# One-hots of the sources with the four chunks innermost, compared as packed 16-bit operands

## The chip, the core and the metric

The kernel runs on one core of a Trainium2 chip. The metric is device time in microseconds of that core, the median over runs; a profile is one further execution, taken by the hardware profiler.

## What is computed

A graph of 3125 nodes with 256 features and 53125 edges (25000 drawn, their reverses, and a loop for each node, sorted by destination) goes through two layers. Each layer adds a graph convolution and a linear attention to its input, then a mixture of experts. The first layer's convolution is the part that this change touches:

```python
def gin_conv(x, src, dst, eps, W1, ln_g, ln_b, W2):
    agg = jax.ops.segment_sum(x[src], dst, num_segments=n)
    h = (1.0 + eps) * x + agg
    h = jax.nn.relu(layer_norm(h @ W1, ln_g, ln_b))
    return h @ W2
```

The sum over edges is done as a product with the adjacency matrix, whose element (s, d) counts the edges from s to d. That matrix is used four times (down, up and the two convolutions of the second layer), so the kernel builds it once, in a stage of its own, and stores it and its transpose to memory.

## The kernel before

The 3125 nodes are 25 tiles (TILES) of 125 rows (ROWS). `build_adjacency` makes the matrix one tile of 125 destinations after the other; a tile is five windows (WPT) of 25 destinations (WIN), called w0 to w4 below. As the edges are sorted by destination, those of a window lie in a few consecutive chunks of 128 edges (CH). A table that an earlier stage has filled says with which chunk each window begins. Four chunks (FIXED) are always taken, and further ones by a loop whose count is read from the table; with this input it runs once.

An edge's source node is split into `low`, its place in its tile of 125, and the number of the tile; the latter and the destination make up `key`. For each chunk VectorE writes two one-hot matrices with 128 edges as rows: `one_s` (125 columns, a one where `low` equals the column) and `one_k` (625 columns, a one where the key, less the window's first key, equals the column's). TensorE multiplies them, one_s as the stationary weights and one_k as the moving operand in pieces of 500 and 125 columns, and sums the chunks of a window in PSUM. ScalarE copies a finished window from PSUM into the tile.

What each engine does, in its own order:
- VectorE, per window (L1201 to L1218): load the first chunk's number (`value_load`, L1203); for the extra chunk `more_s` and `more_k` (L1206, L1208); wait until the matmuls of the window before last are done (L1211); compare all four `one_s` in one instruction over 128x500 elements (L1212), with f16 column numbers against f32 `low`; wait for the window's key operation of ScalarE (L1215); compare the four `one_k` (L1217), each of which releases TensorE.
- ScalarE, per window (`window`, L1230): when TensorE has done the window, copy its two PSUM banks into the tile (L1236, 500 and 125 columns), which lets TensorE go on (`win_read`); then `keys` (L1224) for the window three further on: load that window's first chunk number (L1226) and write `key_here`, four keys less the window's first key (L1227). In between it copies the turned tile out of PSUM (L1250, L1262) and the sums of the down matmuls (L1258).
- TensorE, per tile (`tile`, L1336 on): w0 of this tile; 24 transposes of the tile before (`turn`, L1321); w1; w2; 25 matmuls of the tile before with the projected features (`down`, L1328); one last transpose (L1334); w3; w4. Before w0 it waits until ScalarE has emptied all windows of the tile before (L1308, `win_read`); before the others, all but the last one.
- SyncE stores the tile and its transpose; GpSimd adds the parts of the down sums.

The one-hot buffers and the PSUM banks are double, so VectorE can be two windows ahead of TensorE. The loops of TensorE and ScalarE take tiles 1 to 24 in pairs of an odd and an even one.

Of the kernel before, what the change touches and what calls it, by code (L numbers as in the profile page):

```python
# [18 lines left out]
BF16 = mybir.dt.bfloat16  # L19
F16 = mybir.dt.float16  # L20
I32 = mybir.dt.int32
ALU = mybir.AluOpType
ACT = mybir.ActivationFunctionType
# [6 lines left out]
ROWS = 125  # L30
# [10 lines left out]
WPT = ROWS // WIN  # L41
CH = 128
CHUNKS = -(-EDGES // CH)
CHUNKS_PAD = CHUNKS + 4
FIXED = 4
# [39 lines left out]
class Memory:  # L85
# [7 lines left out]
    def sb(self, name, shape, dt=F32):  # L93
        return self.stack.enter_context(self.nc.sbuf_tensor(f"{self.stage}_{name}", list(shape), dt))
# [96 lines left out]
def two_by_two(eng, count, body):  # L191

    with eng.Fori(0, count // 2) as i:
        body(i * 2, 0, i)
        body(i * 2 + 1, 1, i)
    body(count - 1, 0, count // 2)
# [790 lines left out]
class Edges:  # L987


    def __init__(self, nc, stack, banks):  # L990
        def sb(name, shape, dt=F32):
            return stack.enter_context(nc.sbuf_tensor("edges_" + name, list(shape), dt))

        self.nc = nc
        self.src_i, self.dst_i = sb("src_i", (CH, CHUNKS_PAD), I32), sb("dst_i", (CH, CHUNKS_PAD), I32)
        self.dst_rows_i = sb("dst_rows_i", (128, CHUNK_ROWS), I32)
        self.src_f, self.dst_f = sb("src_f", (CH, CHUNKS_PAD)), sb("dst_f", (CH, CHUNKS_PAD))
        self.dst_rows, self.hi = sb("dst_rows", (128, 4, CH)), sb("hi", (CH, CHUNKS_PAD))
        self.low_all = sb("low", (CH, CHUNKS + FIXED + MORE_MAX))
        self.key_all = sb("key", (CH, CHUNKS + FIXED + MORE_MAX))  # L1000
        self.low, self.key = self.low_all[:, 0:CHUNKS_PAD], self.key_all[:, 0:CHUNKS_PAD]
        self.hi_i, self.off = sb("hi_i", (CH, CHUNKS_PAD), I32), sb("off", (CH, CHUNKS_PAD))
        self.least, self.most = sb("least", (128, 4)), sb("most", (128, 4))
        self.win_first, self.most_chunks = sb("win_first", (128, WINS)), sb("most_chunks", (1, 1))
        self.chunk_no = sb("chunk_no", (128, 4))
        self.rank_up, self.rank_down = sb("rank_up", (128, 4)), sb("rank_down", (128, 4))
        self.here, self.here2 = sb("here", (128, 4, WINS)), sb("here2", (128, 4, WINS))
        self.span, self.span_all = sb("span", (128, 2, 4, WINS)), sb("span_all", (128, 2, 4, WINS))
        self.ends, self.row = sb("ends", (1, 2, WINS)), sb("row", (1, 2, WINS))
        self.table = sb("table", (1, WINS + 4), I32)  # L1010
        self.key_row = sb("key_row", (CH, TILES * WIN), F16)
        self.win_key, self.win_neg = sb("win_key", (CH, WINS)), sb("win_neg", (CH, WINS + 3))
        self.e_in, self.made, self.span_ready, self.spread = banks.zero[25:29]

# [5 lines left out]
    def numbers(self):  # L1020
        p = self.nc.gpsimd
        p.iota(self.key_row[:], [[1, TILES], [TILES, WIN]], base=0, channel_multiplier=0,
               allow_small_or_imprecise_dtypes=True)
        p.iota(self.win_first[:], [[WIN, WINS]], base=0, channel_multiplier=0, allow_small_or_imprecise_dtypes=True)
        p.iota(self.win_key[:], [[WIN * TILES, WINS]], base=0, channel_multiplier=0,
               allow_small_or_imprecise_dtypes=True)
        p.iota(self.win_neg[:], [[-WIN * TILES, WINS + 3]], base=0, channel_multiplier=0,
               allow_small_or_imprecise_dtypes=True)
        p.iota(self.chunk_no[:], [[1, 4]], base=0, channel_multiplier=4,
               allow_small_or_imprecise_dtypes=True).then_inc(self.made, 1)  # L1030
# [79 lines left out]
def build_adjacency(nc, K, D):  # L1110
# [5 lines left out]
    with ExitStack() as st:  # L1116
        m = Memory(nc, st, "adj", K.banks)
        E = K.edges
        low_all, key_all, key_row, win_key, table = E.low_all, E.key_all, E.key_row, E.win_key, E.table
        one_s = [m.sb(f"one_s{i}", (CH, FIXED, ROWS), BF16) for i in range(2)]  # L1120
        one_k = [m.sb(f"one_k{i}", (CH, FIXED, TILES * WIN), BF16) for i in range(2)]
        more_s = [m.sb(f"more_s{i}", (CH, ROWS), BF16) for i in range(2)]
        more_k = [m.sb(f"more_k{i}", (CH, TILES * WIN), BF16) for i in range(2)]
        key_here = [m.sb(f"key_here{w}", (CH, FIXED)) for w in range(WPT)]
        adj = [m.sb(f"tile{i}", (ROWS, TILES, ROWS), BF16) for i in range(2)]
        adj_t = [m.sb(f"tile_t{i}", (ROWS, NODES), BF16) for i in range(2)]
        ps_w = [[m.ps(f"ps_w{i}{j}") for j in range(2)] for i in range(2)]
# [67 lines left out]
        @block.vector  # L1195
        def _(dve):
            v = nc.vector
            more = dve.value_load(table[:, WINS + 3:WINS + 4], min_val=1, max_val=MORE_MAX)

            def tile(t, b, i):  # L1200
                for w in range(WPT):  # L1201
                    win, half = t * WPT + w, (b * WPT + w) % 2
                    first = dve.value_load(table[:, bass.ds(win, 1)], min_val=0, max_val=CHUNKS)  # L1203
                    with dve.Fori(0, more) as n:
                        dve.wait_ge(more_used[half], (i * WPT + (b * WPT + w) // 2) * more + n + 1 + START)
                        v.tensor_scalar(more_s[half][:], K.number_row[:, 0:ROWS],  # L1206
                                        low_all[:, bass.ds(first + n + FIXED, 1)], None, ALU.is_equal)
                        v.tensor_scalar(more_k[half][:], key_row[:], win_key[:, bass.ds(win, 1)],  # L1208
                                        key_all[:, bass.ds(first + n + FIXED, 1)], ALU.add,
                                        ALU.is_equal).then_inc(more_ready[half], 1)  # L1210
                    dve.wait_ge(win_done, win + 1 + START)  # L1211
                    v.tensor_tensor(one_s[half][:], K.number_row[:, None, 0:ROWS].to_broadcast((CH, FIXED, ROWS)),  # L1212
                                    low_all[:, bass.ds(first, FIXED)][:, :, None].to_broadcast((CH, FIXED, ROWS)),
                                    ALU.is_equal)
                    dve.wait_ge(keyed, win + 1 + START)  # L1215
                    for j in range(FIXED):
                        v.tensor_scalar(one_k[half][:, j, :], key_row[:], key_here[w][:, j:j + 1], None,  # L1217
                                        ALU.is_equal).then_inc(one_ready, 1)  # L1218

            two_by_two(dve, TILES, tile)  # L1220

        @block.scalar
        def _(act):
            def keys(t, w):  # L1224
                win = t * WPT + w
                first = act.value_load(table[:, bass.ds(win, 1)], min_val=0, max_val=CHUNKS)  # L1226
                nc.scalar.activation(key_here[w][:], key_all[:, bass.ds(first, FIXED)], ACT.Identity,  # L1227
                                     bias=E.win_neg[:, bass.ds(win, 1)]).then_inc(keyed, 1)

# [46 lines left out]
            for w in range(3):  # L1276
                keys(0, w)
# [11 lines left out]
        def _(pe):  # L1289
# [5 lines left out]
            def add(banks, ones, keys, start, stop):  # L1295
                for bank, (a, z) in enumerate(SPLIT):
                    last = nc.tensor.matmul(banks[bank][0:ROWS, 0:z - a], ones, keys[:, a:z],  # L1297
                                            start=start, stop=stop)
                return last

            def window(t, b, i, w):
                win, half = t * WPT + w, (b * WPT + w) % 2

                def fixed(j, start, stop):
                    pe.wait_ge(one_ready, win * FIXED + j + 1 + START)
                    return add(ps_w[w % 2], one_s[half][:, j, :], one_k[half][:, j, :], start, stop)

                pe.wait_ge(win_read, (win if w == 0 else win - 1) + START)  # L1308
                fixed(0, True, False)
                with pe.Fori(0, more) as n:  # L1310
                    pe.wait_ge(more_ready[half], (i * WPT + (b * WPT + w) // 2) * more + n + 1 + START)
                    add(ps_w[w % 2], more_s[half][:], more_k[half][:], False, False).then_inc(more_used[half], 1)
                for j in range(1, FIXED - 1):
                    fixed(j, False, False)
                fixed(FIXED - 1, False, True).then_inc(win_done, 1)
# [1746 lines left out]
```

## Time and profile before

| | us |
|---|---|
| median of three runs (2312.91 to 2314.59) | 2313.09 |
| span of the profiled execution | 2312.3 |
| of it before the adjacency stage | 135 |
| adjacency stage, to its last evictions | 135 to 446 |
| TensorE busy, whole span | 1990.5 |
| VectorE busy, whole span | 1457.7 |
| VectorE busy, 135 to 446 | 290.8 |
| ScalarE busy, 135 to 446 | 199.6 |

Busy time is that of the engine itself; the work of its sequencer (register arithmetic, loads of registers, waits) is not counted. A row in order of time has its start from the span's beginning and its duration; neighbours of one kind are merged, with their count behind an x, and square brackets hold the idle time of the engine before it and what ended that. A row by line has count, busy time, mean duration in ns and idle time. A label that names who ended a wait is the event that came last before the start, which need not be the one that was waited for.

### The profile page before, as it was taken

The numbers are of one execution on the slowest core, as the hardware profiler recorded it, in microseconds if no ns is written. First come the engines' busy times: TensorE is split into PE (matmuls) and PEld (weight loads), VectorE is DVE, ScalarE is ACT, GpSimd is POOL, SyncE is SP. The second block draws the span as 40 slices with busy tenths as digits, with TensorE's granted clock in tenths as the row PEclk, the third lists the DMA queues.
The fourth block names the chain that finished last, engine by engine and source line by source line (L and its number), as shares of the span: only waits on it lengthen the run. The fifth ranks groups of instructions, "written<-read, shape, count | busy, mean of one in ns | idle before, by whom it ended". The sixth has DMA issues, their size and how long they took to land. (4 is left out here: it accounts for less than half of the span.)

```text
span 2312.3 us, 41614 instructions
## 1 busy us (share of the span) xinstructions
PE 1990.5 (86%) x12047; PEld 1624.9 (70%) x12047; DVE 1457.7 (63%) x3635; ACT 1046.2 (45%) x1950; POOL 557.0 (24%) x613
## 2 busy tenths in 40 slices
PE   5979989798886659995997998689999965999998
PEld 3557767566533449995556776478888855999998
DVE  4779999788625565554656222499999656444443
ACT  3546666455404516663541442266666411333332
POOL 1101111266505615552400000000000001454443
PEclk9989999887896569997999998889999957999999
DMA  3023444500295102224202443012211092643232
GB/s 83 0 75 124 134 135 135 149 1 1 62 231 178 41 25 66 70 70 111 48 0 61 124 135 87 6 55 54 68 54 54 0 326 67 164 81 77 46 49 34
DMA packets 90654, 189.74 MB, mean 82 GB/s; under 512 B 14121, under 2 KB 58432, under 8 KB 90570
## 3 DMA queue, kind: packets, MB, share of 16 engines
q1 hardware_dynamic: 72906, 157.31, 23.5%
q0 software_dynamic: 17664, 31.47, 6.5%
q8 instruction: 33, 0.54, 0.1%
q14 instruction: 51, 0.42, 0.1%
HBM read 124.22 MB, written 64.52 MB: 82 GB/s over the span
## 5 line engine op out<-in xcount | busy, mean ns | idle before, releaser
L2310 PEld LDWEIGHTS experts_ps_h<-experts_xt,experts_up 128*128 128x128 f32 x2944 | 351.2, 194 | 10.3 <-issue 3.3
L2310 PE MATMUL experts_ps_h<-experts_xt,experts_up 128*128 128x128 f32 x2944 | 352.4, 277 | 3.0 <-DVE experts_xt L2432 1.8
L2937 PE MATMUL gat_ps_o<-Y,gat_prob_t 125*125 125x256 f32 x1250 | 273.9, 379 | 0.0
L2937 PEld LDWEIGHTS gat_ps_o<-Y,gat_prob_t 125*125 125x125 f32 x1250 | 232.7, 188 | 33.8
L2322 PE MATMUL experts_ps_o<-experts_down,experts_hid 128*128 128x256 f32 x960 | 226.7, 379 | 0.0
L2370 ACT ACTIVATE experts_down<-down 128x1024 f32 (+1 forms) x120 | 138.8, 1157 | 175.6 <-DVE experts_out L2420 77.1
L1297 PE MATMUL adj_ps_w<-adj_one_k,adj_one_s 128*125 128x500 bf16 x1000 | 175.0, 304 | 38.6 <-DVE adj_one_k L1217 32.4
L2402 DVE COPY experts_up<-up 128x1024 f32 (+1 forms) x184 | 123.5, 701 | 111.2 <-issue 68.8
L2322 PEld LDWEIGHTS experts_ps_o<-experts_down,experts_hid 128*128 128x128 f32 x960 | 173.2, 190 | 18.7
L2269 POOL DMA_INDIRECT experts_rows<-expert_rows,slot_src x120 | 120.3, 1003 | 165.4 <-POOLq L2037 89.2
L1217 DVE TENSOR_SCALAR adj_one_k<-edges_key_row,adj_key_here 128x625 bf16<-128x625 f16 x500 | 158.8, 380 | 0.2 <-ACT adj_key_here L1227 0.2
L1297 PEld LDWEIGHTS adj_ps_w<-adj_one_k,adj_one_s 128*125 128x125 bf16 x1000 | 98.6, 138 | 83.8 <-DVE adj_one_k L1217 37.4
L2614 PE MATMUL gcn_ps<-Yp,gcn_wide 125*125 125x512 f32 x625 | 147.3, 398 | 3.9 <-ACT gcn_wide L2604 3.9
L2276 POOL DMA_INDIRECT out<-experts_out,slot_dst x64 | 103.2, 1612 | 179.1 <-DVE experts_out L2425 93.2
L2614 PEld LDWEIGHTS gcn_ps<-Yp,gcn_wide 125*125 125x125 f32 x625 | 117.0, 187 | 34.1 <-issue 4.3
L2907 ACT ACTIVATE gat_prob_t<-gat_ps_t 125x500 f32<-125x500 f32 (+1 forms) x175 | 79.3, 564 | 120.9 <-PE gat_ps_t L2930 120.9
L2412 DVE TENSOR_TENSOR experts_hid<-experts_gate,experts_ps_h 128x512 f32<-128x512 f32 x64 | 44.0, 687 | 137.7 <-ACT experts_gate L2361 137.7
L1236 ACT ACTIVATE adj_tile<-adj_ps_w 125x500 bf16<-125x500 f32 x250 | 95.0, 435 | 64.7 <-PE adj_ps_w L1297 57.4
L2345 ACT ACTIVATE experts_xt<-experts_ps_t 128x256 f32<-128x256 f32 x64 | 24.6, 384 | 211.2 <-PE experts_ps_t L2299 211.2
L2604 ACT ACTIVATE gcn_wide<-QT 125x3125 fp32r<-125x3125 bf16 x25 | 70.4, 2821 | 76.7 <-PE gcn_ps L2614 71.0
L503 PE MATMUL front_ps_kv<-front_wkv,front_xt 128*125 128x512 f32 x200 | 98.5, 616 | 0.0
L1554 POOL MEMSET route_below<- 125x125 f32 x1 | 0.2, 203 | 392.4 <-POOLq L2751 392.4
(439 smaller groups left out, 3862.3 us busy)
## 6 DMA issues: line engine op xcount, KB each, us to landing
adjacency<-adj_tile SPq DMA_DIRECT2D x25, 683.6 KB
adjacency_t<-adj_tile_t SPq DMA_DIRECT2D x25, 683.6 KB
QT<-adjacency SPq DMA_DIRECT2D x25, 683.6 KB
cnt<-adjacency_t SPq DMA_DIRECT2D x25, 683.6 KB
up<-in_L_ffn_w SPq DMA_DIRECT2D x32, 512.0 KB
adj_in<-adjacency_t SPq DMA_DIRECT2D x13, 683.6 KB
QT<-adjacency_t SPq DMA_DIRECT2D x12, 683.6 KB
down<-in_L_ffn_w SPq DMA_DIRECT2D x16, 512.0 KB
```

The lines of the kernel that those rows point to most:

```text
L503: last = nc.tensor.matmul(ps_kv[u % 2][0:ROWS, :], xt[b][:, k, cols], wkv[:, k, :], start=(k == 0), stop=(k == KC - 1))
L1217: v.tensor_scalar(one_k[half][:, j, :], key_row[:], key_here[w][:, j:j + 1], None, ALU.is_equal).then_inc(one_ready, 1)
L1236: last = nc.scalar.activation(adj[b][:, a:z, w * WIN:(w + 1) * WIN], ps_w[w % 2][bank][0:ROWS, 0:(z - a) * WIN].rearrange("p (s d) -> p s ...
L1297: last = nc.tensor.matmul(banks[bank][0:ROWS, 0:z - a], ones, keys[:, a:z], start=start, stop=stop)
L2269: nc.gpsimd.indirect_dma_start(out=rows[t % 8][:], out_offset=None, in_=table, in_offset=bass.IndirectOffsetOnAxis(ap=K.slot_src[:, t:t + ...
L2276: nc.gpsimd.indirect_dma_start(out=sums[:], out_offset=bass.IndirectOffsetOnAxis(ap=K.slot_dst[:, t:t + 1], axis=0), in_=out[t % 4][:], in ...
L2310: last = nc.tensor.matmul(ps[:, h * 128:(h + 1) * 128], w[:, k * H + h * 128:k * H + (h + 1) * 128], xt[b][:, k, :], start=(k == 0), stop= ...
L2322: last = nc.tensor.matmul(ps_o[b][:, 0:C], hid[b][:, h * 128:(h + 1) * 128], downs[b][:, h * C:(h + 1) * C], start=(h == 0), stop=(h == HB ...
L2370: nc.scalar.activation(downs[r % 2][:], X.downs[:, bass.ds(place, 1), :].rearrange("p e w -> p (e w)"), ACT.Copy).then_inc(down_copied, 1)
L2402: last = nc.vector.tensor_copy(ups[r % 2][n][:], X.ups[n][:, bass.ds(place, 1), :].rearrange("p e w -> p (e w)"))
L2614: last = nc.tensor.matmul(ps[b][0:ROWS, :], wide[b][:, s * ROWS:(s + 1) * ROWS], K.Yp[:, s, :], start=(s == 0), stop=(s == TILES - 1))
L2937: last = nc.tensor.matmul(ps_o[b][0:ROWS, 0:C], prob_t[:, s * ROWS:(s + 1) * ROWS], K.Y[:, s, :], start=(s == 0), stop=(s == TILES - 1))
```

## The change

In the edge lists (`Edges`), a new table `number_wide` of 125x4 f16 numbers is written once on GpSimd, behind the one of the keys: each column number stands there four times in a row. `one_s` is laid out as columns by chunks instead of chunks by columns, so the four chunks of one column lie side by side. Before the key operation ScalarE copies the window's four `low` from the f32 list into `low_here`, an f16 tile of four columns, one per window of a tile. VectorE compares `number_wide` with `low_here`, both f16, into bf16, in one instruction of 128x500 as before; it now waits for ScalarE's key operation ahead of this comparison and not behind it. TensorE takes the weights of chunk j from `one_s` with a step of four elements. Nothing else differs.

```diff
+        self.number_wide = sb("number_wide", (CH, ROWS, FIXED), F16)
...
+        p.iota(self.number_wide[:], [[1, ROWS], [0, FIXED]], base=0, channel_multiplier=0,
+               allow_small_or_imprecise_dtypes=True)
...
-        one_s = [m.sb(f"one_s{i}", (CH, FIXED, ROWS), BF16) for i in range(2)]
+        one_s = [m.sb(f"one_s{i}", (CH, ROWS, FIXED), BF16) for i in range(2)]
...
+        low_here = [m.sb(f"low_here{w}", (CH, FIXED), F16) for w in range(WPT)]
...
                     dve.wait_ge(win_done, win + 1 + START)
-                    v.tensor_tensor(one_s[half][:], K.number_row[:, None, 0:ROWS].to_broadcast((CH, FIXED, ROWS)),
-                                    low_all[:, bass.ds(first, FIXED)][:, :, None].to_broadcast((CH, FIXED, ROWS)),
-                                    ALU.is_equal)
                     dve.wait_ge(keyed, win + 1 + START)
+                    v.tensor_tensor(one_s[half][:], E.number_wide[:],
+                                    low_here[w][:, None, :].to_broadcast((CH, ROWS, FIXED)), ALU.is_equal)
...
+                nc.scalar.activation(low_here[w][:], low_all[:, bass.ds(first, FIXED)], ACT.Copy)
                 nc.scalar.activation(key_here[w][:], key_all[:, bass.ds(first, FIXED)], ACT.Identity,
                                      bias=E.win_neg[:, bass.ds(win, 1)]).then_inc(keyed, 1)
...
-                    return add(ps_w[w % 2], one_s[half][:, j, :], one_k[half][:, j, :], start, stop)
+                    return add(ps_w[w % 2], one_s[half][:, :, j], one_k[half][:, j, :], start, stop)
```

## Rows read from the trace of the kernel before

**Rows 1.** Stretch and length, busy PE, PEld, DVE, ACT, POOL; clock; DMA, GB/s
```profile
285.00:335.00 50.00, 45.28 (x417) 35.02 (x416) 48.58 (x148) 34.19 (x86) 5.88 (x12) 1.00 0.39 125
```

**Rows 2.** TensorE in order of time, tiles 13 and 14: start, duration, line, operation
```profile
293.03 0.48 PE L1297 MATMUL adj_ps_w<-adj_one_k,adj_one_s 128*125 128x500 bf16 x2 [1.32 <-DVE adj_one_k L1217]
...
294.55 1.55 PE L1321 MATMUL adj_ps_t<-ident_b,adj_tile 125*125 125x125 bf16 x24
...
298.66 2.25 PE L1328 MATMUL adj_ps_d<-Y,adj_tile 125*125 125x193 bf16 x25
...
304.68 0.48 PE L1297 MATMUL adj_ps_w<-adj_one_k,adj_one_s 128*125 128x500 bf16 x2 [1.00 <-ACT adj_tile L1236]
...
306.19 1.55 PE L1321 MATMUL adj_ps_t<-ident_b,adj_tile 125*125 125x125 bf16 x24
...
307.58 0.43 PE L1297 MATMUL adj_ps_w<-adj_one_k,adj_one_s 128*125 128x500 bf16 x2
...
310.67 2.25 PE L1328 MATMUL adj_ps_d<-Y,adj_tile 125*125 125x193 bf16 x25
...
317.00 0.48 PE L1297 MATMUL adj_ps_w<-adj_one_k,adj_one_s 128*125 128x500 bf16 x2 [1.31 <-DVE adj_one_k L1217]
```

**Rows 3.** TensorE, turn and down of the first even tile and of the last
```profile
162.86 1.55 PE L1321 MATMUL adj_ps_t<-ident_b,adj_tile 125*125 125x125 bf16 x24
...
167.31 2.25 PE L1328 MATMUL adj_ps_d<-Y,adj_tile 125*125 125x193 bf16 x25
...
425.29 1.55 PE L1321 MATMUL adj_ps_t<-ident_b,adj_tile 125*125 125x125 bf16 x24
...
429.39 2.25 PE L1328 MATMUL adj_ps_d<-Y,adj_tile 125*125 125x193 bf16 x25
```

**Rows 4.** ScalarE in order of time around the ends of tiles 13 and 14
```profile
302.35 0.76 ACT L1236 ACTIVATE adj_tile<-adj_ps_w 125x500 bf16<-125x500 f32 x2 [0.82 <-PE adj_ps_w L1297]
303.59 0.30 ACT L1227 ACTIVATE adj_key_here<-edges_key,edges_win_neg 128x4 f32 x1 [0.48 <-issue]
303.79 0.75 ACT L1236 ACTIVATE adj_tile<-adj_ps_w 125x500 bf16<-125x500 f32 x2
...
314.37 0.76 ACT L1236 ACTIVATE adj_tile<-adj_ps_w 125x500 bf16<-125x500 f32 x2 [0.83 <-PE adj_ps_w L1297]
315.91 0.30 ACT L1227 ACTIVATE adj_key_here<-edges_key,edges_win_neg 128x4 f32 x1 [0.78 <-issue]
316.12 0.74 ACT L1236 ACTIVATE adj_tile<-adj_ps_w 125x500 bf16<-125x500 f32 x2
```

**Rows 5.** ScalarE sequencer, line 1226: min, median, max ns
```profile
L1226 ACTq TENSOR_LOAD <-edges_table x126: 274/332/1232, 134.1 to 434.8; - x126
```

**Rows 6.** VectorE by line: shapes, count, busy us, mean ns, idle before
```profile
L1212 DVE TENSOR_TENSOR adj_one_s<-number_row,edges_low 128x500 bf16<-128x500 f16 x125 | 83.5, 668 | 0.9 <-PE adj_ps_w L1297 0.9
...
L2790 DVE TENSOR_TENSOR cnt<-cnt,ident_b 125x125 bf16 x20 | 4.4, 221 | 0.0
...
L1099 DVE TENSOR_TENSOR edges_row<-edges_ends,edges_row 1x125 f32<-1x125 f32 x1 | 0.3, 277 | 0.1
```

**Rows 7.** VectorE in order of time, one window to the next
```profile
310.41 0.67 DVE L1212 TENSOR_TENSOR adj_one_s<-number_row,edges_low 128x500 bf16<-128x500 f16 x1
...
312.69 0.67 DVE L1212 TENSOR_TENSOR adj_one_s<-number_row,edges_low 128x500 bf16<-128x500 f16 x1
```

**Rows 8.** ScalarE by line in the stage, the eviction of 125 columns
```profile
L1236 ACT ACTIVATE adj_tile<-adj_ps_w 125x125 bf16<-125x125 f32 x125 | 33.7, 269 | 0.0
```

**Rows 9.** GpSimd in order of time in the first stage
```profile
10.06 1.06 POOL L1022 IOTA edges_key_row<- 128x625 f16 x1 [3.31 <-issue]
...
17.47 1.25 POOL L413 COPY XN<-front_xn 125x1280 f32<-125x1280 f32 x1 [5.65 <-DVE front_xn L345]
```

**Rows 10.** TensorE's weight loads by line
```profile
L2937 PEld LDWEIGHTS gat_ps_o<-Y,gat_prob_t 125*125 125x125 f32 x1250 | 232.7, 188 | 33.8
...
L1297 PEld LDWEIGHTS adj_ps_w<-adj_one_k,adj_one_s 128*125 128x125 bf16 x1000 | 98.6, 138 | 83.8 <-DVE adj_one_k L1217 37.4 <-issue 11.1 <-ACT adj_tile L1236 2.3
```

## The prediction

> **What bounds the kernel now.** The page's chain of work that ended last reaches back only through the expert stage at the end, so it says nothing here; I went to the adjacency stage by its time, 135 to 436 us, and read three views. First the busy time by stretches: VectorE (DVE) is busy 48.6 of 50 us, TensorE 45.3, ScalarE 34.2, at a granted clock of 1.00, which is TensorE's 2.4 GHz level [rows 1]. Read alone, this says that VectorE is the bound. Second, the order of TensorE's work over two tiles [rows 2]. Let w0 to w4 be the five windows of a tile. In tile 13 the turn matmuls start at 294.55, the down matmuls at 298.66: 4.11 us for 24 transposes and the windows w1 and w2. The transposes take 1.39 us (306.19 to 307.58 in tile 14), which leaves 2.72 for two windows, 1.36 us each, ten chunks without a hole. In tile 14 the same stretch takes 4.48: w2 waited 0.37 us for VectorE's one-hots. That is the only place in a tile where TensorE waits for VectorE, and only in even tiles. All odd tiles read 4.10 or 4.11. The twelve even tiles read 4.45 in the first and 4.10 in the last [rows 3]; of the ten between, eight are 0.28 to 0.38 us over 4.10 and two are 0.05 and 0.18 over it. The twelve excesses sum to 3.2 us. From the start of the down matmuls to the next tile's w0 it is 6.02 us in tile 13 and 6.33 in tile 14 [rows 2].
>
> Third, who ends that last piece. TensorE's w0 waits until ScalarE has emptied w4 of the tile before (L1308, its wait on win_read). The label at 317.00 names VectorE, but w0 needs only the first of its four key one-hots, and what ended just before is ScalarE's eviction of w4: 316.12 + 0.74 = 316.86, and w0 follows 0.14 later [rows 4]. In tile 13 it is 303.79 + 0.75 = 304.54, and w0 again 0.14 later. And w4's eviction starts where the key operation of w3 lets it: key at 303.59, eviction at 303.79; key at 315.91, eviction at 316.12. The matmuls of w4 were done earlier: one window of 1.36 us behind w3's eviction start (302.35 and 314.37) gives 303.71 and 315.73, so the key holds w4's eviction for 0.08 us in the odd tile and 0.39 in the even one. The key is late because its sequencer first loads the window's chunk number from the table, 0.27 to 1.23 us [rows 5]. So the tile's loop is TensorE, then ScalarE's key and eviction, then TensorE; VectorE runs beside it at nearly the same pace and adds 3.2 us in the whole stage.
>
> **VectorE's part.** The comparison for the four source one-hots, 128x500, takes 668 ns, 125 times [rows 6]. With 16-bit operands throughout, its nearest row is the 125x125 all-bf16 operation at 221 ns; the f32 one of 125 elements takes 277. From 277 and 668 the unpacked slope is 391 / 375 = 1.04 ns an element and the fixed part 147 ns; the packed row then has (221 - 147) / 125 = 0.59 ns an element, and 500 elements give 443 ns, or 407 at half the unpacked slope. I take 0.42 us: 0.25 us less a window, 31 us less VectorE work in the stage. One VectorE window is now 2.28 us [rows 7]; it becomes about 2.03, five in 10.15 us, against 11.65 and 12.32 us of a tile [rows 2]. VectorE can be at most two windows ahead, since one_s waits for the matmuls of the window before last. With the faster comparison that wait holds it until w0's matmuls are done, some 1.5 us into the tile; all of w2's one-hots are then ready within one VectorE window, at 3.5 us, and TensorE asks for the first of them behind w0, the turn and w1, at 1.5 + 1.4 + 1.4 = 4.3 us. So the holes in w2 go: **-3.2 us**, between 0 and -3.2, and I take it whole because 0.8 us are left over. No more can come of it, since TensorE waits for VectorE nowhere else. What is late next is the ScalarE key.
>
> **The copy on ScalarE.** Each window gets one more ScalarE operation of 128x4, ahead of the key, with an address of its own to compute. In front of w3's key it lies in the piece that ends the tile, in all 24 tiles that are followed by a turn, and since the key already holds the eviction (0.08 and 0.39 us), every ns of it counts. Its cost is not in the trace. From above: the key has the same shape and holds the engine 0.20 to 0.21 us (303.59 to 303.79, 315.91 to 316.12) [rows 4]. From below: 0, if it fits into the end of the table load; below nothing it can't be, it takes nothing away in ScalarE. The eviction of 125 columns, without a bias operand, takes 269 ns beside the key's 300 for 4 columns [rows 4, 8], so the copy should be clearly cheaper than the key; I take 0.12 us. 24 x 0.12 = **+2.9 us**, between 0 and 24 x 0.21 = +5.0. The Trainium skill, ScalarE: Activation LUTs, section What ACT_TABLE_LOAD costs, gives 186 ns plus 0.833 per element for an ACTIVATE with immediate operands, some 93 more per pointer operand, and an overlap of 93 between neighbours; by it the copy costs an estimated 0.10 us and the 24 of them 2.3. The trace agrees on the key (one pointer operand, 283 by the page, 300 here). The copies of w0, w1 and w2 lie earlier: ScalarE sits idle 0.83 us before w3's eviction [rows 4], which covers 3 x 0.12; without that cover they would cost as much again each. The copies of w4 come behind the eviction that w0 waits for.
>
> **The moved wait.** VectorE now waits for the key before one_s instead of before one_k. Queued behind it are one_s, the four one_k and the next window's more_s and more_k; TensorE waits for those. The key for a window is made three windows ahead (w3's key, at 315.91, serves w1 of the next tile, whose one_s can't start before w4's matmuls end at 315.73 in any case, while TensorE wants it only behind w0 and the turn, near 319.9), so it costs nothing; without that lead it would cost a key's 0.3 us a window. The new row of numbers on GpSimd is smaller than the 1.06 us one before it and lies in a 5.65 us idle stretch [rows 9]: nothing.
>
> **The weights.** TensorE now loads each source one-hot with its columns 8 bytes apart. Now a load of 125 columns takes 138 ns in the profile, the f32 ones, 4 bytes apart, 188 [rows 10]. In the stream 24 loads and matmuls of 125 columns take 1.39 us, 58 ns a pair [rows 2], so a load behind a 125-column matmul has no room: each ns more is paid, by one of the two loads of a chunk, 4 chunks x 5 windows x 25 tiles = 500 times (the other load hides behind a 500-column matmul). Bounds: 0 and, by the step from 2 to 4 bytes, 50 ns = 25 us; by the step taken three times, 75 us. Below nothing it can't be: no spacing is denser than the one there is. I take 0, nearest to the bf16 row, as the bytes per element stay the same and f32 differs in more than spacing. The Trainium skill, SBUF — State Buffer, section Door 1: The DMA port swizzle (its note on cachelines), says that an access at full rate needs two hits in each 16-byte line. Columns 8 bytes apart have exactly two, so by it the price is 0 too, but at the edge; no run here shows it.
>
> **The sum.** -3.2 + 2.9 = -0.3 us on the profiled 2312.3 us of span, beside which the median of the runs, 2313.09, has 0.8 us more. Behind the stage everything starts from its end, so I carry the difference over unchanged: **2312.8 us**. By the bounds of the stall and the copy: -3.2 to +5.0, 2309.9 to 2318.1.
>
> **The rivals.**
> A, the forecast: VectorE leaves the path, ScalarE's copy takes nearly all of it back. 0.72.
> B, slower: the weight load pays for its spacing, one mechanism, in 500 loads. It speaks for it that the load has no slack, against it that element size and count stay. At 50 ns: +25, 2338 us; it decides the sign from about 10 ns a load on (5 us). 0.16.
> C, the change doesn't do what it says: the comparison stays at 668 ns. Then VectorE keeps its pace, the copy only eats into w2's holes (0.24 of some 0.37 us in two tiles), and the time stays 2313. 0.06.
> D, faster: the busy share is right after all and the stage follows VectorE, so that all 31 us come out: 2282 us. For it speaks 97% busy; against it that the w0 of every tile starts 0.14 us behind ScalarE's eviction, not behind VectorE. 0.06.
>
> **The numbers.** About 0.2%, 4.6 us, is what a measurement of this kernel can tell from no change. A lies within it but for its upper end (0.02 slower); C lies within it; B is slower but for loads dearer by less than 10 ns (0.02); D is faster, with 0.02 of A for a table load that falls more luckily. Faster 0.08, same 0.76, slower 0.16. The range runs from 2309 to 2322: A with the bounds of its costs, C, and B up to some 18 ns a load; left out are D and the rest of B, under 0.2.
>
> **What would show it.** Right: one_s near 0.42 us; VectorE well under 97% busy, with idle time before one_s ended by the window's matmuls; turn to down at 4.10 in even tiles too; key to eviction in w3 about 0.12 us longer counted from the table load; the stage within 2 us of its old length. Wrong: a pair of window matmuls beyond 0.27 us (B), one_s still at 0.67 (C), or a piece from down to w0 that shrinks (D).

## The result, and the profile after

| | before | after |
|---|---|---|
| median of the runs, us | 2313.00 | 2334.76 (2333.25 to 2342.54) |
| ratio, 95% interval | | 1.0103 [1.0083, 1.0123] |
| span of the profiled execution, us | 2312.3 | 2332.7 |

(Four runs each; the median before is over the four that stand beside the changed kernel.) The kernel became slower by 21.8 us. Rival B came true, not the forecast. In the changed kernel the lines have moved by 3 to 5: the comparison is L1217, the key one-hots L1220, ScalarE's copy L1230, its key L1231, its eviction L1240, the window matmuls L1301, turn L1325, down L1332.

The busy time of the same 50 us as in [rows 1], in the same columns:

```profile
285.00:335.00 50.00, 45.11 (x386) 41.33 (x385) 41.47 (x137) 32.06 (x96) 3.43 (x12) 1.00 0.39 125
```

VectorE fell from 48.58 to 41.47 us; the weight loads (PEld, the second) rose from 35.02 to 41.33, although 31 fewer of them fit into the stretch. The clock is 1.00 as before, 2.4 GHz. TensorE's queue does less in the same time and its loads are what grew.

The groups of the adjacency stage by line and form (count, then busy us and mean ns, then idle before and who ended it):

```profile
L1301 PEld LDWEIGHTS adj_ps_w<-adj_one_k,adj_one_s 128*125 128x125 bf16 x1000 | 154.8, 204 | 62.0 <-issue 44.2 <-DVE adj_one_k L1220 2.0 <-ACT adj_tile L1240 1.0
...
L1301 PEld LDWEIGHTS adj_ps_w<-adj_more_k,adj_more_s 128*125 128x125 bf16 x250 | 24.9, 140 | 2.2 <-issue 0.4
...
L1217 DVE TENSOR_TENSOR adj_one_s<-edges_number_wide,adj_low_here 128x500 bf16<-128x500 f16 x125 | 52.0, 416 | 9.8 <-PE adj_ps_w L1301 7.8 <-ACT adj_key_here L1231 0.5
```

The comparison does what it promised: 416 ns instead of 668 [rows 6]. The 1000 loads of `one_s` take 204 ns instead of 138 [rows 10]. The second row is a control inside the same profile: the extra chunk's `more_s` is still laid out densely, has the same 125 columns, runs on the same line, and its loads stay at 140.

TensorE in order of time over two tiles, to be held against [rows 2]:

```profile
301.86 0.54 PE L1301 MATMUL adj_ps_w<-adj_one_k,adj_one_s 128*125 128x500 bf16 x2 [1.27 <-ACT adj_tile L1240]
...
303.59 1.55 PE L1325 MATMUL adj_ps_t<-ident_b,adj_tile 125*125 125x125 bf16 x24
...
308.12 2.25 PE L1332 MATMUL adj_ps_d<-Y,adj_tile 125*125 125x193 bf16 x25
...
314.73 0.54 PE L1301 MATMUL adj_ps_w<-adj_one_k,adj_one_s 128*125 128x500 bf16 x2 [1.16 <-ACT adj_tile L1240]
...
316.41 1.55 PE L1325 MATMUL adj_ps_t<-ident_b,adj_tile 125*125 125x125 bf16 x24
...
320.94 2.25 PE L1332 MATMUL adj_ps_d<-Y,adj_tile 125*125 125x193 bf16 x25
```

From turn to down it is 4.53 us in both tiles, and no label in between names VectorE: the hole of the even tile is gone, and 4.53 is pure work. Less the 24 transposes (1.39) and the two extra chunks (0.27 each), eight chunks are left: 0.32 us each, against (4.11 - 1.39 - 0.55) / 8 = 0.27 before. That is 52 ns a chunk (0.42 / 8), and 500 of them are 26 us.

ScalarE at the end of the same tile, to be held against [rows 4]:

```profile
312.04 0.76 ACT L1240 ACTIVATE adj_tile<-adj_ps_w 125x500 bf16<-125x500 f32 x2 [1.05 <-PE adj_ps_w L1301]
313.53 0.21 ACT L1230 ACTIVATE adj_low_here<-edges_low 128x4 f16 x1 [0.73 <-issue]
313.64 0.30 ACT L1231 ACTIVATE adj_key_here<-edges_key,edges_win_neg 128x4 f32 x1
313.85 0.74 ACT L1240 ACTIVATE adj_tile<-adj_ps_w 125x500 bf16<-125x500 f32 x2
```

The copy sets the key back by 0.11 us (313.53 to 313.64); 0.12 was foreseen.

### The profile page after: what moved, and what is told of

It reads as the page before. It is cut to its first block and busy times, and to the rows that moved or that the text cites. A ratio compares the mean times of both kernels' runs of the same rounds, so it can differ in the third digit from the quotient of the medians.

```text
span 2332.7 us, 41871 instructions
## 1 busy us (share of the span) xinstructions
PE 2007.4 (86%) x12047; PEld 1678.5 (72%) x12047; DVE 1433.7 (61%) x3635; ACT 1057.3 (45%) x2078; POOL 543.2 (23%) x614
## 5 line engine op out<-in xcount | busy, mean ns | idle before, releaser
L1301 PE MATMUL adj_ps_w<-adj_one_k,adj_one_s 128*125 128x500 bf16 x1000 | 198.5, 329 | 39.3 <-ACT adj_tile L1240 30.1
L1301 PEld LDWEIGHTS adj_ps_w<-adj_one_k,adj_one_s 128*125 128x125 bf16 x1000 | 154.8, 204 | 62.0 <-issue 44.2
L1220 DVE TENSOR_SCALAR adj_one_k<-edges_key_row,adj_key_here 128x625 bf16<-128x625 f16 x500 | 157.1, 380 | 0.0
L1240 ACT ACTIVATE adj_tile<-adj_ps_w 125x500 bf16<-125x500 f32 x250 | 94.9, 434 | 81.8 <-PE adj_ps_w L1301 75.7
L2934 PE MATMUL gat_ps_t<-ident_f,gat_prob 125*125 125x125 f32 x625 | 74.1, 277 | 23.0 <-DVE gat_small L2822 23.0
```

The costliest lines, as they stand in the source:

```text
L1240: last = nc.scalar.activation(adj[b][:, a:z, w * WIN:(w + 1) * WIN], ps_w[w % 2][bank][0:ROWS, 0:(z - a) * WIN].rearrange("p (s d) -> p s ...
```

## The stage in two sums

For all kernels below, each tile's stretch is cut at the starts of turn and down in TensorE's order and summed: from turn to down (w1 and w2, where VectorE could hold TensorE) over all 25 turns, of which the last, 1.44 us, holds no window; and from down to the next turn (w3, w4, the wait for ScalarE, w0) over the 24 that have a next turn. Both are in us and come from one profiled execution each; "load" is the mean of `one_s`'s weight loads in ns, the time is the median in us with its ratio to before.

| kernel | turn to down | down to turn | load | time | ratio, 95% interval |
|---|---|---|---|---|---|
| before | 103.1 | 182.7 | 138 | 2313 to 2315 | |
| after | 110.3 | 199.3 | 204 | 2334.76 | 1.0103 [1.0083, 1.0123] |
| spacing alone | 133.0 | 197.4 | 203 | 2356.98 | 1.0192 [1.0173, 1.0212] |
| copy alone | 103.1 | 183.6 | 138 | 2314.02 | 1.0004 [0.9990, 1.0017] |
| after, even split | 101.0 | 183.8 | 195 | 2312.65 | 0.9997 [0.9985, 1.0009] |
| before, even split | 103.2 | 182.1 | 138 | 2311.89 | 0.9991 [0.9979, 1.0002] |
| after, 4 bytes | 100.3 | 179.6 | 140 | 2310.33 | 0.9976 [0.9966, 0.9987] |
| after, 16 bytes | 135.4 | 227.7 | 321 | 2393.63 | 1.0347 [1.0327, 1.0366] |
| 4 bytes, two copies | 100.3 | 178.7 | 140 | 2308.66 | 0.9974 [0.9964, 0.9984] |
| before, banks | 113.6 | 166.4 | 138 | 2306.31 | 0.9966 [0.9954, 0.9978] |
| after, even split, banks | 118.8 | 159.7 | 195 | 2297.75 | 0.9939 [0.9917, 0.9961] |
| 4 bytes, banks | 111.0 | 157.4 | 140 | 2302.95 | 0.9949 [0.9932, 0.9966] |

After against before, that is +7.2 and +16.5, 23.7 us in all; the profiled spans differ by 20.4 and the medians by 21.8. (The first turn starts at 151.3 us in the profile of before and at 148.5 after, so the stage itself began 2.8 us earlier; from profile to profile it began between 147.8 and 151.3.) The profiled execution of "after, even split, banks" took 2306.46 us, well above that kernel's median, and the one of "4 bytes, banks" 2299.90, so the sums of these two can't be held against each other.

TensorE's idle time before w0, summed over tiles 1 to 24, shows what ScalarE's side costs: 27.0 us before, 27.9 with the copy alone, 29.4 in the changed kernel, 23.4 with 4 bytes, 22.6 with two copies and 22.7 with 16 bytes. In the last two it is 0.94 us in nearly every tile, the least that any kernel shows in which w0 waits for w4's eviction.

## Experiments

**The spacing alone.** The kernel before, with its unpacked comparison, but written into the new layout:

```diff
-        one_s = [m.sb(f"one_s{i}", (CH, FIXED, ROWS), BF16) for i in range(2)]
+        one_s = [m.sb(f"one_s{i}", (CH, ROWS, FIXED), BF16) for i in range(2)]
...
-                    v.tensor_tensor(one_s[half][:], K.number_row[:, None, 0:ROWS]...
+                    v.tensor_tensor(one_s[half][:].rearrange("p r f -> p f r"), K.number_row[:, None, 0:ROWS]...
...
-                    return add(ps_w[w % 2], one_s[half][:, j, :], one_k[half][:, j, :], start, stop)
+                    return add(ps_w[w % 2], one_s[half][:, :, j], one_k[half][:, j, :], start, stop)
```

> The kernel before with one edit: one_s is laid out as columns by chunks, so TensorE loads its weights with a step of 8 bytes; the comparison stays unpacked (f32 low), no copy on ScalarE, the wait stays where it was. Theory S (the spacing of the weights costs: a load of source one-hots takes 204 ns in the changed kernel against 138 before, and the half of them behind 125-column matmuls is exposed): loads near 200 ns, turn to down near 4.5 us instead of 4.11, total 2330 to 2337 us. Theory C (the copy on ScalarE and the moved wait lengthen the end of each tile): 2313 us, as nothing of that is in this kernel.

Measured: 2356.98 us, 1.0192 [1.0173, 1.0212], outside of both expectations. Its groups by line:

```profile
L1212 DVE TENSOR_TENSOR adj_one_s<-number_row,edges_low 128x500 bf16<-128x500 f16 x123 | 157.5, 1280 | 0.0
L1297 PEld LDWEIGHTS adj_ps_w<-adj_one_k,adj_one_s 128*125 128x125 bf16 x974 | 150.6, 203 | 84.6 <-DVE adj_one_k L1217 54.9 <-issue 11.6 <-ACT adj_tile L1236 2.5
```

TensorE's w0 and w2 of a tile in order of time:

```profile
300.58 0.54 PE L1297 MATMUL adj_ps_w<-adj_one_k,adj_one_s 128*125 128x500 bf16 x2 [0.95 <-DVE adj_one_k L1217]
...
306.06 0.54 PE L1297 MATMUL adj_ps_w<-adj_one_k,adj_one_s 128*125 128x500 bf16 x2 [0.68 <-DVE adj_one_k L1217]
```

The loads rise to 203 ns without the copy and without the packed operands, so that rise comes from the spacing. But VectorE's comparison doubled as well, 668 to 1280, because it now writes in steps of 8 bytes, and TensorE waits for VectorE in both windows. The time of this run therefore says nothing of the load's price.

**The copy alone.** The kernel before, with ScalarE's copy into a tile that nobody reads:

```diff
+        low_here = [m.sb(f"low_here{w}", (CH, FIXED), F16) for w in range(WPT)]
...
+                nc.scalar.activation(low_here[w][:], low_all[:, bass.ds(first, FIXED)], ACT.Copy)
                 nc.scalar.activation(key_here[w][:], key_all[:, bass.ds(first, FIXED)], ACT.Identity,
```

> The kernel before with the ScalarE copy of the four low values ahead of the key and nothing else; nobody reads the copy. Theory S: the copy lengthens the end of a tile by 0.11 us, and VectorE's pace of 2.28 us a window sets the length of two tiles anyway, so 2312 to 2316 us. Theory C: the copy is what costs, 2330 us or more.

Measured: 2314.02 us, no difference that the interval shows (-2.3 to +3.9 us), as theory S had it. By the table the copy costs nothing from turn to down and 0.9 us from down to turn. By itself it doesn't make a kernel 22 us slower.

**The loads kept, but hidden.** The changed kernel, with a window's 625 columns split 325 and 300 instead of 500 and 125, in TensorE's matmuls and ScalarE's evictions. The loads keep their spacing; each now stands behind a matmul that is long enough:

```diff
-                for bank, (a, z) in enumerate(((0, 20), (20, 25))):
+                for bank, (a, z) in enumerate(((0, 13), (13, 25))):
...
-                for bank, (a, z) in enumerate(SPLIT):
+                for bank, (a, z) in enumerate(((0, 13 * WIN), (13 * WIN, 25 * WIN))):
```

> The changed kernel with the 625 moving columns of a chunk cut into 325 and 300 instead of 500 and 125 (the two PSUM banks and ScalarE's two copies cut alike). Spacing, packed comparison, copy and moved wait stay. Theory S: each weight load now lies behind 300 or 325 columns, 0.13 us, longer than the 0.06 us that the load lacked room for; a chunk is back near 0.27 us and the total at 2309 to 2315 us. Theory C: the end of the tile stays as long, 2330 to 2336 us.

Its loads by line, and two tiles of TensorE in order of time:

```profile
L1301 PEld LDWEIGHTS adj_ps_w<-adj_one_k,adj_one_s 128*125 128x125 bf16 x1000 | 146.1, 195 | 47.6 <-DVE adj_one_k L1220 30.9 <-issue 11.9 <-ACT adj_tile L1240 2.1
```

```profile
293.73 1.55 PE L1325 MATMUL adj_ps_t<-ident_b,adj_tile 125*125 125x125 bf16 x24
297.88 2.25 PE L1332 MATMUL adj_ps_d<-Y,adj_tile 125*125 125x193 bf16 x25
...
305.48 1.55 PE L1325 MATMUL adj_ps_t<-ident_b,adj_tile 125*125 125x125 bf16 x24
309.62 2.25 PE L1332 MATMUL adj_ps_d<-Y,adj_tile 125*125 125x193 bf16 x25
```

The load is nearly as dear (195 ns), and yet turn to down is back at 4.15 and 4.14, and the time at 2312.65 us. So the dearer load costs time only where it stands behind 125 columns, and that is where the 22 us come from.

The same split in the kernel before is the control:

> The kernel before with the same cut into 325 and 300, as a control of the cut by itself. Theories S and C alike: the loads were hidden or as long as the matmul before them, so the cut gives nothing, 2310 to 2315 us; what it should give or cost is to be taken off the run of the changed kernel with that cut.

It took 2311.89 us, 0.9991 [0.9979, 1.0002]: the split itself gives nothing.

**Half the step.** The changed kernel, with the four chunks kept in two pairs, each of columns by two chunks. Copy, packed comparison and wait stay; the table `number_wide` needs each number only twice, and the comparison reads it for both pairs:

```diff
-        self.number_wide = sb("number_wide", (CH, ROWS, FIXED), F16)
+        self.number_wide = sb("number_wide", (CH, ROWS, 2), F16)
...
-        one_s = [m.sb(f"one_s{i}", (CH, ROWS, FIXED), BF16) for i in range(2)]
+        one_s = [m.sb(f"one_s{i}", (CH, 2, ROWS, 2), BF16) for i in range(2)]
...
-                    v.tensor_tensor(one_s[half][:], E.number_wide[:],
+                    v.tensor_tensor(one_s[half][:], E.number_wide[:, None, :, :].to_broadcast((CH, 2, ROWS, 2)),
...
-                    return add(ps_w[w % 2], one_s[half][:, :, j], one_k[half][:, j, :], start, stop)
+                    return add(ps_w[w % 2], one_s[half][:, j // 2, :, j % 2], one_k[half][:, j, :], start, stop)
```

> The changed kernel with the four chunks kept in two pairs (each pair columns by chunks): the copy on ScalarE, the 16-bit comparison and the edge lists stay, and a chunk's columns lie 4 bytes apart instead of 8. Theory L (a load pays for the number of 16-byte lines it touches, and two hits in a line or more are free): four hits in a line here, loads back at 138 to 145 ns, turn to down back at 4.10 to 4.15 us, time 2311 to 2315 us. Theory E (a load pays for not being contiguous, whatever the step): loads near 200 ns, turn to down 4.5 us, time 2331 to 2338. Theory G (it pays by steps, as the f32 loads at 188 ns against 138 suggested): loads 170 to 190 ns, time 2320 to 2330.

**Twice the step.** The changed kernel, with each column's four chunks at the head of eight places:

```diff
-        one_s = [m.sb(f"one_s{i}", (CH, ROWS, FIXED), BF16) for i in range(2)]
+        one_s = [x.bitcast(BF16)[:, 0:8 * ROWS].rearrange("p (r f) -> p r f", f=8)
+                 for x in (E.dst_rows_i[:], E.dst_rows[:].rearrange("p q e -> p (q e)"))]
...
-                    v.tensor_tensor(one_s[half][:], E.number_wide[:],
+                    v.tensor_tensor(one_s[half][:, :, 0:FIXED], E.number_wide[:],
```

> The changed kernel with each column's four chunks at the head of eight places, in two buffers that are no longer in use by then: a chunk's columns lie 16 bytes apart, one in each 16-byte line. Everything else as in the changed kernel; the comparison writes runs of four elements. Theory L (price by 16-byte lines touched): the load touches twice as many lines as in the changed kernel, 260 ns or more, turn to down above 4.9 us, time above 2350. Theory E (price for not being contiguous): loads stay near 204 ns, time 2331 to 2340, provided the comparison stays near 416 ns.

The loads and comparisons by line, first with 4 bytes, then with 16:

```profile
L1217 DVE TENSOR_TENSOR adj_one_s<-edges_number_wide,adj_low_here 128x500 bf16<-128x500 f16 x125 | 53.5, 428 | 3.1 <-ACT adj_key_here L1232 1.6
...
L1302 PEld LDWEIGHTS adj_ps_w<-adj_one_k,adj_one_s 128*125 128x125 bf16 x1000 | 100.4, 140 | 76.2 <-DVE adj_one_k L1221 30.8 <-issue 11.0 <-ACT adj_tile L1241 1.9
```

```profile
L1302 PEld LDWEIGHTS adj_ps_w<-adj_one_k,edges_dst_rows_i 128*125 128x125 bf16 x448 | 111.5, 321 | 26.6 <-issue 21.5 <-ACT adj_tile L1241 0.9
...
L1218 DVE TENSOR_TENSOR edges_dst_rows_i<-edges_number_wide,adj_low_here 128x500 bf16<-128x500 f16 x57 | 23.9, 419 | 17.1 <-PE adj_ps_w L1302 17.1
```

And a tile of TensorE's, the same two again:

```profile
302.00 1.55 PE L1326 MATMUL adj_ps_t<-ident_b,adj_tile 125*125 125x125 bf16 x24
...
306.12 2.25 PE L1333 MATMUL adj_ps_d<-Y,adj_tile 125*125 125x193 bf16 x25
```

```profile
302.57 1.55 PE L1326 MATMUL adj_ps_t<-ident_b,adj_tile 125*125 125x125 bf16 x24
...
308.15 2.25 PE L1333 MATMUL adj_ps_d<-Y,adj_tile 125*125 125x193 bf16 x25
```

At 4 bytes the load is back at 140 ns, turn to down at 4.12, the time at 2310.33 us, 0.9976 [0.9966, 0.9987]. At 16 bytes it is 321 ns, 5.58 us and 2393.63 us, 1.0347 [1.0327, 1.0366]. The comparison is the same in all three (428, 416 and 419 ns). The layout of `one_s` alone moves the time by 24 us one way and 59 the other. At 16 bytes the load takes 0.183 us more than before and a chunk 0.185 ((5.58 - 4.10) / 8), so there it is paid whole.

Theory E falls, as columns 4 bytes apart aren't contiguous and cost nothing, and so does G's price of 170 to 190 ns. Theory L's count of 16-byte lines fits: 125 columns at steps of 2, 4, 8 and 16 bytes lie in 16, 32, 63 and 125 such lines, and the loads take 138, 140, 204 and 321 ns. From 32 to 63 lines it is 64 ns more and from 63 to 125 another 117, about 2 ns a line; below 32 it is flat. L's other half, that two hits in a line are free, does not hold: at 8 bytes a line has two. That the lines are 16 bytes wide is not shown: the columns span 250, 500, 1000 and 2000 bytes, and a price for each byte beyond some 500 fits these four loads as well.

**The copy twice.** The kernel with 4 bytes, with one more copy:

```diff
                 nc.scalar.activation(low_here[w][:], low_all[:, bass.ds(first, FIXED)], ACT.Copy)
+                nc.scalar.activation(low_again[w][:], low_all[:, bass.ds(first, FIXED)], ACT.Copy)
```

> The kernel with the chunks in pairs, and ScalarE's 128x4 copy of the low numbers done twice, the second into a tile that nobody reads. Theory K (the prediction's: every ns ahead of w3's key is paid in all 24 tiles): 0.11 us x 24 = 2.6 us more than the paired kernel, 2313, and the stretch from down to turn longer by 0.11 in odd and even tiles. Theory H (ScalarE's register load ends before the engine is free, or w4's matmuls end last, in the tiles where the load is short, so the copy is mostly covered): under 1 us more, 2310 to 2311.5, and the stretch unchanged in the odd tiles.

Measured: 2308.66 us, 0.9974 [0.9964, 0.9984] against 0.9976 with one copy. Down to turn is 178.7 us against 179.6. The second copy costs nothing, so theory H's account holds (the time lies below its 2310 to 2311.5), and K falls. ScalarE at the end of a tile, w3's eviction, copies, key, w4's eviction:

```profile
307.36 0.76 ACT L1243 ACTIVATE adj_tile<-adj_ps_w 125x500 bf16<-125x500 f32 x2 [0.48 <-PE adj_ps_w L1304]
308.08 0.21 ACT L1232 ACTIVATE adj_low_here<-edges_low 128x4 f16 x1
308.19 0.19 ACT L1233 ACTIVATE adj_low_again<-edges_low 128x4 f16 x1
308.29 0.28 ACT L1234 ACTIVATE adj_key_here<-edges_key,edges_win_neg 128x4 f32 x1
308.72 0.77 ACT L1243 ACTIVATE adj_tile<-adj_ps_w 125x500 bf16<-125x500 f32 x2
```

No "issue" ahead of the first copy: the register load is done when the eviction ends. And the key ends at 308.57 (308.29 + 0.28), before w4's eviction starts at 308.72: nothing is held here. So the piece that the copy was charged to depends on the register load, and that has two lengths. In the even tile with the copy alone (first row) and in an even tile with 4 bytes (second), the load of w3's chunk number (min, median, max; one load each), and below them the busy time of just these stretches (columns as in [rows 1], the last but one is the DMA share):

```profile
L1227 ACTq TENSOR_LOAD <-edges_table x1: 1116/1116/1116, 312.7 to 312.7; - x1
```

```profile
L1230 ACTq TENSOR_LOAD <-edges_table x1: 627/627/627, 309.9 to 309.9; - x1
```

```profile
312.75:313.85 1.10, 1.10 (x10) 0.70 (x8) 1.10 (x4) 0.66 (x2) 0.20 (x1) 1.00 0.99 284
```

```profile
309.90:310.55 0.65, 0.65 (x7) 0.50 (x6) 0.65 (x3) 0.65 (x2) 0.42 (x2) 1.00 0.94 288
```

Both loads fall into the stores of a tile, but the first packet of the stores is on its way 0.08 us before the first load starts, and 0.13 us after the second has started. That holds throughout. In tiles 1 to 24 of before, after, copy alone, 4 bytes and two copies, w3's load takes 1.06 to 1.13 us where the stores are already running when it starts, 0.58 to 0.79 where their first packet comes 0.07 to 0.23 us later, and 0.27 to 0.41 where it comes later still. In the changed kernel they are running in every tile, with two copies in none. SyncE issues these stores right behind ScalarE's last copy of the turned tile, so a busier ScalarE puts off the stores, and with them the slow load. That order is read off 120 tiles; no run here moved the stores alone, so that they make the load slow is argued and not shown.

**Opening w0.** Three kernels in which the PSUM banks alternate through the tiles and w0 waits, as the other windows do, for the window before last:

```diff
-                        ps_w[w % 2][bank][0:ROWS, 0:(z - a) * WIN].rearrange("p (s d) -> p s d", d=WIN),
+                        ps_w[(b * WPT + w) % 2][bank][0:ROWS, 0:(z - a) * WIN].rearrange("p (s d) -> p s d", d=WIN),
...
-                    return add(ps_w[w % 2], one_s[half][:, j, :], one_k[half][:, j, :], start, stop)
+                    return add(ps_w[half], one_s[half][:, j, :], one_k[half][:, j, :], start, stop)
...
-                pe.wait_ge(win_read, (win if w == 0 else win - 1) + START)
+                pe.wait_ge(win_read, win - 1 + START)
```

First in the kernel before:

> The kernel before with the PSUM banks of the windows alternating through the tiles (five is odd, so w4 and the next w0 shared theirs), and w0 waiting only until the window before last is emptied, as the other windows do. TensorE no longer stands 1.0 us at w0 of every tile. Theory P (the loop is TensorE, then ScalarE, then TensorE, with VectorE beside it at nearly the same pace): TensorE's wait goes, but VectorE needs five windows of 2.28 us, 11.4 us a tile against 11.9 now, so the time falls by at most 12 us, to 2301 to 2308. Theory D (VectorE holds the stage already): no change, 2311 to 2315.

2306.31 us, 0.9966 [0.9954, 0.9978]. Its busy time, and w0 and w2 of a tile:

```profile
285.00:335.00 50.00, 46.87 (x432) 35.82 (x431) 49.86 (x151) 34.01 (x88) 5.55 (x12) 1.00 0.44 141
```

```profile
297.67 0.48 PE L1297 MATMUL adj_ps_w<-adj_one_k,adj_one_s 128*125 128x500 bf16 x2 [0.41 <-DVE adj_one_k L1217]
...
302.42 0.48 PE L1297 MATMUL adj_ps_w<-adj_one_k,adj_one_s 128*125 128x500 bf16 x2 [0.33 <-DVE adj_one_k L1217]
```

With ScalarE's wait gone, VectorE is busy 49.86 of 50 us and TensorE waits for it in both windows. So the loop did run over TensorE and ScalarE, with VectorE close behind. Then with the changed kernel and the even split, and with 4 bytes:

> The changed kernel with both window matmuls made equal (325 and 300 columns instead of 500 and 125, which hides the dearer load) and with the PSUM banks alternating through the tiles, so that w0 doesn't wait for w4's eviction. Theory P: the load is hidden, w0 no longer waits, and the faster comparison on VectorE can pay: a tile takes what TensorE is busy, about 10.5 to 10.9 us, against 11.9, so 25 to 33 us less than before, 2280 to 2290. Theory S (ScalarE's chain of key and eviction holds the tile in any case): 2308 to 2314.

> The kernel with the chunks in pairs (columns 4 bytes apart, loads at 140 ns) and the PSUM banks alternating through the tiles, w0 waiting as the other windows do; the split stays 500 and 125 columns. Theory P (with the comparison at 0.42 us VectorE is no longer the bound once w0's wait is gone; TensorE is): 10.7 us a tile against 11.60 in the paired kernel, time 2288 to 2296. Theory R (VectorE's own register loads, 0.7 to 1.3 us long while a tile is stored, hold it and through it w2 of every second tile, as in the even-split kernel with such banks): about 11.3 us a tile, time 2297 to 2305. The split itself should not matter: the even-split kernel's 2298 is the mark.

2297.75 us, 0.9939 [0.9917, 0.9961], in ten runs from 2292.93 to 2313.11: outside both of its theories. And 2302.95 us, 0.9949 [0.9932, 0.9966]: in theory R's range. Both beat both kernels; their intervals overlap, and which is the better stays open. Both fall short of what their theories P named (2280 to 2290, 2288 to 2296). With 4 bytes, w2 of an even tile on TensorE, and VectorE over the windows ahead of it, the first with a hole behind it and the second without:

```profile
294.91 0.49 PE L1302 MATMUL adj_ps_w<-adj_one_k,adj_one_s 128*125 128x500 bf16 x2 [1.15 <-DVE adj_one_k L1221]
```

```profile
291.66 1.26 DVE L1221 TENSOR_SCALAR adj_one_k<-edges_key_row,adj_key_here 128x625 bf16<-128x625 f16 x4
293.62 0.26 DVE L1210 TENSOR_SCALAR adj_more_s<-number_row,edges_low 128x125 bf16<-128x125 f16 x1 [0.70 <-issue]
...
294.48 1.26 DVE L1221 TENSOR_SCALAR adj_one_k<-edges_key_row,adj_key_here 128x625 bf16<-128x625 f16 x4
295.65 0.25 DVE L1210 TENSOR_SCALAR adj_more_s<-number_row,edges_low 128x125 bf16<-128x125 f16 x1
```

and the register loads of VectorE beside these two:

```profile
L1207 DVEq TENSOR_LOAD <-edges_table x1: 1248/1248/1248, 291.6 to 291.6; - x1
```

```profile
L1207 DVEq TENSOR_LOAD <-edges_table x1: 301/301/301, 294.4 to 294.4; - x1
```

VectorE's own load of the chunk number takes 1.25 us while the tile is stored (DMA share 0.94 from 291.40 to 292.70) against 0.30 without stores. With the register work behind it, some 0.8 us, it outlasts what VectorE has queued, and the window starts 0.70 us late; the window before it had started 0.78 us late in the same way, and w2 pays for both. In this profile turn to down is 4.11 to 4.16 us in the odd tiles, in the even ones up to tile 6 and in the last; the hole sets in with tiles 8 and 10 (4.43 and 4.62) and is full from 12 to 22 (5.63 to 5.78). In the profile of the even split it is there in all even tiles but the last (5.62 to 5.82). Why it sets in where it does stays open.

## Why the prediction was wrong, point by point

- **What bounds the kernel:** right. Opening w0 took 8.5 us out of the kernel before (2314.77, its median beside that run, to 2306.31), and VectorE was the bound right behind it.
- **VectorE's part:** 0.42 us was predicted, 416 ns measured. (Type and order of the operands changed together; no run tells which of the two made it faster.) The holes of w2: 103.1 to 100.3 with the load's price away, 2.8 us of the 3.2. That no more could come of it was wrong. With the copy in both, down to turn fell by 4.0 us more with the faster comparison (183.6 to 179.6, copy alone against 4 bytes). By the reading above, which is not shown, ScalarE's register load then no longer falls so late into the stores.
- **The copy:** its price was right (0.11 us), its place only in part. The least that w0 waits is 0.94 us, and before the change it waited 0.94 to 1.01 behind every odd tile: there the key held w4's eviction for 0.07 us at most, and "every ns of it counts" did not hold. Charged with +2.9 us, the copy alone cost 0.9, and doubled it cost nothing more. In the changed kernel, where the register load is long in all 24 tiles, w0's waits grew by 2.4 us; no run takes the copy out of that kernel, so its share of this stays open.
- **The moved wait:** nothing, as predicted: the key ended 0.5 us of idle time before the comparison in 125 windows.
- **The weights:** this is the step that failed: the price of the spacing, put at 0. The prediction set the bounds 0, 25 and 75 us and took 0, "nearest to the bf16 row, as the bytes per element stay the same". That the load has no room behind 125 columns, and that it would be paid 500 times, was right; the term was mis-sized: 66 ns more a load, some 52 of them paid, about 25 us. Rival B's 50 ns was close by luck, as its reasoning was wrong. The 188 ns of the f32 loads [rows 10] are not the price of 4 bytes: bf16 columns at 4 bytes load in 140. The Trainium skill, SBUF — State Buffer, section Door 1: The DMA port swizzle, stood beside the 0: two hits in each 16-byte line, it says, are enough for full bandwidth. The trace disagrees for weight loads: two hits took 204 ns, four took 140, and the measurement decides. The same note says that each access that crosses to a new line pays a penalty. That fits the rise from 140 to 204 and 321 ns, but not the 138 and 140, where twice the lines cost nothing.
- **The sum:** a tile now takes 4.535 us from turn to down on average, against 4.10 in the odd tiles before, 54 ns a chunk. In the 24 stretches from turn to down 192 chunks at 54 ns are 10.4 us; less the holes' 3.2 that is the 7.2 measured. From down to turn, 2.4 of the 16.5 us are w0's longer waits, and the other 14.1 are 50 ns for each of 284 chunks. The whole, 23.7 us in the stage, carried over to the end almost unchanged (21.8). With the loads put right, at 4 bytes, the change gives 2310.33 where before stands at 2314.77, so even the forecast's own branch, without change, was 4 us too slow: the holes gave 2.8 us of the 3.2, but from down to turn it is 3.1 us less instead of the copy's 2.9 more.
- **The chances:** B had 0.16, and the range stopped at 18 ns a load. A cost bounded only from above and below, paid 500 times on the path, deserved more weight than the choice of one end.

## What to carry to other kernels

When a layout is turned to please one engine, look at who reads it next: here the packed comparison won 0.25 us a window, most of it off the path, and the strided weights lost 0.05 us a chunk on it. Interleave no wider than needed: pairs gave the comparison the same speed and left the load alone. And a dearer weight load was free behind a longer matmul (195 ns behind 300 columns or more), so the shortest matmul of a pair decides what a layout costs.

## What the runs showed of the hardware that was not expected

- A weight load of 125 bf16 columns took 138, 140, 204 and 321 ns at column steps of 2, 4, 8 and 16 bytes.
- VectorE's unpacked 128x500 comparison took 668 ns writing densely and 1280 ns writing bf16 in steps of 8 bytes. The packed one, writing runs of four elements with a gap of four, was not slowed (419 ns).
- A load of one register from SBUF on ScalarE or VectorE took 0.27 to 0.32 us while no DMA ran, and mostly 0.6 to 1.5 while a tile was being stored (DMA share near 1).
